# A two-layer kernel with experts: in VectorE's order the weighted result of a pass stands ahead of the low halves, not behind them

## What was changed

One line of `experts` changes: the order of the four functions in VectorE's list. The lags stay. At position p VectorE now does the result of pass p-5 first, then the low half of x for p-1, the low half of the activations for p-3, and at the end, as before, the activations of p-2.

```diff
-            in_turns(dve, (1, x_low), (3, low), (5, result), (2, gated))
+            in_turns(dve, (5, result), (1, x_low), (3, low), (2, gated))
```

## What the kernel has to compute

```python
logits = x @ router_w + router_b
top_w, sel = jax.lax.top_k(logits, TOP_K)          # TOP_K = 2 of 8 experts
top_w = jax.nn.softmax(top_w, axis=-1)
tok_w = zeros((T, E)).at[arange(T)[:, None], sel].add(top_w)

def body(acc, params):
    Wgu, bgu, Wd, bd, w_e = params                 # Wgu 128 x 512, Wd 256 x 128
    gu = x @ Wgu + bgu
    gate, up = jnp.split(gu, 2, axis=-1)
    act = (up + 1.0) * (gate * sigmoid(1.702 * gate))
    out = act @ Wd + bd
    return (acc + out * w_e[:, None], None)
```

## Where the time went without the edit

| | before |
|---|---|
| median of 3 runs | 1250.66 us (1250.34 to 1253.23) |
| the profiled execution | 1251.38 us |
| its span | 1249.6 us |
| TensorE matmul busy | 1063.2 us, 85% |
| TensorE weight load busy | 860.0 us, 69% |
| VectorE busy | 876.3 us, 70% |
| ScalarE busy | 721.7 us, 58% |
| POOL busy | 580.4 us, 46% |

### Its profile

The page is one execution under the profiler, slowest core; times in us unless marked ns, Lnnn a source line. Parts: engine busy times, 40 slices in busy tenths (PEclk is TensorE's granted clock), DMA queues, the critical chain, the costliest instruction groups (busy, mean ns, idle before and its releaser), DMA issues. The chain is left out here.

```text
span 1249.6 us, 39818 instructions
## 1 busy us (share of the span) xinstructions
PE 1063.2 (85%) x12967; PEld 860.0 (69%) x12968; DVE 876.3 (70%) x2181; ACT 721.7 (58%) x1446; POOL 580.4 (46%) x630
## 2 busy tenths in 40 slices
PE   5799999999967887887887614999999999999994
PEld 4478877787753476666676504888888888888884
DVE  5677777777752478777877632777777777777774
ACT  1277656575623467676667303666666666666662
POOL 0435655656457134655565540444444444444443
PEclk9899999999996889999999756999999999999997
DMA  8111110011003011112112284111111111111100
GB/s 300 26 36 29 36 28 28 28 28 45 12 3 102 17 35 53 60 56 62 62 52 64 62 120 72 55 48 45 48 53 49 49 46 46 50 51 49 32 18 1
DMA packets 72324, 64.18 MB, mean 51 GB/s; under 512 B 9812, under 2 KB 58227, under 8 KB 72237
## 3 DMA queue, kind: packets, MB, share of 16 engines
q1 hardware_dynamic: 57132, 43.46, 12.9%
q0 software_dynamic: 10016, 17.16, 4.5%
q10 hardware_dynamic: 5090, 2.32, 1.4%
HBM read 33.44 MB, written 24.72 MB: 47 GB/s over the span
## 5 line engine op out<-in xcount | busy, mean ns | idle before, releaser
L1318 POOL DMA_INDIRECT out<-e_y,e_xg x184 | 182.3, 991 | 78.9 <-issue 78.9
L1366 PE MATMUL e_ps<-e_xt,w_hl 128*128 128x256 f16 x736 | 202.8, 276 | 18.6 <-ACT e_act L1422 17.2
L1367 PE MATMUL e_ps<-e_xt,w_hl 128*128 128x256 f16 x736 | 202.0, 275 | 0.0
L1368 PE MATMUL e_ps<-e_xt,w_hl 128*128 128x256 f16 x736 | 202.0, 274 | 0.0
L1443 DVE SCALAR_TENSOR_TENSOR e_hid_hl<-e_hid,e_hid_hl 128x512 f16<-128x512 f32 x184 | 127.4, 693 | 102.5 <-ACT e_hid_hl L1416 102.4
L1416 ACT ACTIVATE e_hid_hl<-e_hid 128x512 f16<-128x512 f32 x184 | 115.9, 630 | 134.3 <-DVE e_hid L1437 134.3
L1383 PE MATMUL e_ps<-w_hl,e_hid_hl 128*128 x736 | 153.2, 223 | 0.0
L1382 PE MATMUL e_ps<-w_hl,e_hid_hl 128*128 x736 | 151.8, 223 | 0.0
L1384 PE MATMUL e_ps<-w_hl,e_hid_hl 128*128 x736 | 150.8, 220 | 0.0
L251 POOL TENSOR_SCALAR vm<-v,early 128x512 f32<-128x512 f32 x96 | 148.6, 1563 | 0.0
L810 POOL DMA_INDIRECT rows<-m_rows,m_place x128 | 127.8, 998 | 44.3 <-issue 44.3
(11 more groups left out here) (249 smaller groups left out, 2562.1 us busy)
## 6 DMA issues: line engine op xcount, KB each, us to landing
e_xg<-rows SPq DMA_DIRECT2D x92, 133.0 KB, 2.2
resid<-in_x SPq DMA_DIRECT2D x8, 1024.0 KB, 14.2
xb<-in_x SPq DMA_DIRECT2D x32, 256.0 KB, 2.7
m_rows<-resid SPq DMA_DIRECT2D x32, 256.0 KB, 2.7
out<-e_y,e_xg POOLq DMA_INDIRECT x184, 2.3
m_w_f<-in_L_ffn_gate_up_proj SPq DMA_DIRECT2D x1, 2048.0 KB, 8.6
rows<-m_rows,m_place POOLq DMA_INDIRECT x128
rows<-nobody SPq DMA_DIRECT2D x15, 133.0 KB, 10.2
```

The costliest lines, as they stand in the source:

```text
L1318: nc.gpsimd.indirect_dma_start(out_rows, bass.IndirectOffsetOnAxis(ap=who, axis=0), y[:, slot, i, :], None, bounds_check=B * TOK - 1, oob_ ...
L1366: t.matmul(o, hi, x2[0], start=True, stop=False)
L1367: t.matmul(o, hi, x2[1], start=False, stop=False)
L1368: last = t.matmul(o, lo, x2[0], start=False, stop=True)
```

## Measured

Faster: a run takes 3.0% less time than it did.

| | before | after |
|---|---|---|
| median | 1251.95 us (1250.34 to 1255.55, 4 runs) | 1214.16 us (1212.31 to 1216.59, 4 runs) |
| the profiled execution | 1251.38 us | 1216.59 us |
| its span | 1249.6 us | 1214.8 us |

The ratio is 0.970, 95% interval 0.9681 to 0.972: faster by 3.0%, 37.8 us by the medians. The forecast was 1217 us with a range of 1207 to 1234.

A forecast was written before the change was run, and what follows sets the result against it. The prediction took a VectorE-ScalarE ring, not TensorE, as the bound. Savings of 31.4 us (loop), 1.5 (positions outside) and about 1 (drain) sum to 33.9; 1251.38 - 33.9 = 1217.5, less 0.7 for the median: 1217 us, range 1207 to 1234.

The forecast's parts named there:

- a ring: Expert stage: VectorE and ScalarE wait for each other every pass; 1.37 + 0.61 + 0.52 = 2.50 us per position.
- The new ring: VectorE's steps in the new order: 1.98 us without the low half of x, 2.15 with; 4.13 per pair, before 5.00.
- TensorE takes over: Expert stage: the bound passes to TensorE, two turns taking 37.70 us against 40.55; eleven rounds save 31.4 us.
- the boundary: Between loop turns on TensorE: branching and unpacking expert numbers cost 1.88 us per two turns, and this stays.
- The stalls behind a boundary: TensorE just after a turn boundary: three positions with two pairs of transposes take 7.02 us.
- The drain: End of the stage: last gated to last result takes 4.27 us; one result leaves the path, saving about 1 us.
- The positions outside the loop: About five more positions in the first and last turn save 0.3 us each, 1.5 us.
- The register instructions: VectorE's threshold calculations for result, at most 0.61 us, now lie under gated's 0.60 us and count as nothing.
- The sum: Savings of loop, positions outside it and drain: 33.9 us in all.
- First rival: Outer products on TensorE take 1.02 us from instruction supply, not waits: no change, 1250, or halfway, about 1234; chance 0.13.
- Second rival: Result heading VectorE's queue waits 0.90 us for outer products still running: 57 us slower, 1308; 0.05 with everything else slower.
- Third rival: The boundary gap is covered and the stage ends on the VectorE ring alone: 1196 to 1210; chance 0.07.

## Review

### Why the prediction was right

**The bound was a ring, not TensorE: right, shown.** Less work for TensorE changed nothing in the old order (ratios 0.9994 and 0.9997), and another order that opens the ring, with the result as late as before, gave 1217.76 us.

**The new ring, 4.13 us per pair: 2% too long.** It cannot be seen in the changed kernel, since TensorE hides it; with TensorE relieved it is 4.04, because the low half of x takes 0.33 us to the next start and not the 0.42 of its record.

**TensorE takes over at 37.70 us per two turns: 37.3.** The positions without stall were right to the hundredth (4.41 for 2 x 2.09 + 0.22 = 4.40). The step that was mis-sized is the boundary. I kept the whole 1.88 us; the two gaps measure 1.57, less 0.12 that matmuls in a row would need anyway, so about 1.45. That is the 0.40 us between 37.70 and 37.30, and over eleven rounds 4.4 us: the later rounds save 11 x (40.55 - 37.30) = 35.8 us against the 31.4 forecast. The loop's first round takes 38.4 to 38.5 us, 1.1 more, for a reason that I did not look into, and the whole loop saves 35.0. The reason that I gave, the queue's own work, was right for the look-up. The branch, which I had counted with it, costs nothing by itself; it only takes 0.4 us of the queue's lead, which shows when a look-up stands behind it. And "it stays" was wrong: the work stays at 1.1 us, but the queue comes to it further ahead of the array, so less of it shows. I had this only as a bound.

**The stalls behind a boundary** stayed as read: the pair behind it takes 4.54 to 4.57.

**The drain: 1 us forecast, 1.1 measured** from the start of the last gated to the end (16.9 us before, 15.8 after). Last gated to last result is 1202.42 - 1198.94 = 3.48 us instead of 4.27. **The positions outside the loop: 1.5 us forecast, 1.9 measured**, of which 1.4 lie in the last turn ahead of the last gated.

**The register instructions at nothing: right.** Result follows gated after 0.60 us (905.98 to 906.58).

**The sum: 33.9 us forecast, 37.9 measured in the stage, 37.8 by the medians.** Nearly all of the 4 us between them lies in the loop, at its boundaries. The 34.8 of the profiled spans are closer to the forecast only by luck, since the later start of the stage took 3.1.

**First rival, TensorE bound by its supply: wrong as a bound.** Outer passes take 0.78 us in every pair of 4.41, 56 ns for each of 14 matmuls and weight loads. The 81 ns that the Trainium skill ("TensorE: Matmul & The Clock Gate", Back-to-back issue gap) gives for one matmul of 128 columns in a sustained stream is not what this trace shows.

**Second rival, result waits at the head: wrong here, and real with one position less of lag.** I misjudged its price, because I followed only the waiting instruction's own chain and not that of the low half of x queued behind it.

**Third rival, the boundary is covered: wrong.** 1.57 us of it still show per two turns, and without them TensorE, not VectorE's 4.04 us, would still be the bound: with the look-up gone the pairs keep 4.41 us.

### What to carry to other kernels

When two engines wait for each other once in every pass, write down the steps between them, and put into the gap whatever the waiting engine has to do anyway; here that was worth 3%, and a different order of the same idea nearly as much. Judge an engine with overlapping records by the distance of its starts, and ask what a work-saving edit would be worth only after you know which engine sets the pace: the same bias matmuls were worth 30 us or nothing. Before an instruction is moved to the head of a queue, check the age of what it waits for: here, with one position less, everything queued behind it paid, 160 us against the changed kernel.

### What the hardware showed that I had not expected

TensorE crosses turn boundaries with a backward branch without any gap when there is nothing to look up at them (35.28 us for eight pairs of 4.41), but a look-up at a boundary shows as 0.55 to 1.03 us in spite of the queued matmuls, although its register load lasts 0.3. It takes 1.1 us from the start of the load to the next matmul wherever it stands at a boundary, and what shows is this less the lead that the queue has over the array: 1.22 and 0.78 us where TensorE had been held by others, 1.03 and 0.55 where it had not, 0.79 and 0.40 without the bias matmuls. Two loads in a row show as 1.73 us against 1.58 apart, and a load between inner and outer matmuls costs the stalls behind it instead.
